# Five products after the last scan in PSUM banks of their own, and one list for the order of the end

### What does this kernel compute?

```
h = tok(x, positions)                        # 4 batches x 512 positions x 64
n = layernorm(h)
y1 = ssm_f(n)                                # per step: hs = hs*exp(dt*A) + dt*B*x ; y = sum_n hs*C
y2 = ssm_b(flip(layernorm(y1)*w + b))        # then y*silu(z) @ out_w.T + out_b
h = h + flip(y2) + gelu(conv3(n))
z = layernorm(h)
w = z @ wr + br                              # routing weight of each position
sel = the 255 positions with the largest w   # of 512
y = gelu(z @ w1 + b1) @ w2 + b2
out = h + z + where(sel, y * w, 0)
```

### Which lines change?

Five products, named in `OWN`, leave the two shared banks: the rank count, the second up product, the down product and the variance of unit 7 go to banks 0 to 3, and the down product of unit 6 to bank 4. Each has its own pair of semaphores, and waits once for the end of what used its bank during the scans. One list, `tail`, replaces the slots after the last scan, for units 7 and 6 together. The first half of unit 7's rank count now holds two of the four groups of comparisons instead of three. The down product of unit 6 is split in two halves, with the route product of unit 7 between them. VectorE does the last two readouts instead of three, and the sums of the last four states wait for one readout each instead of for a pair.

```diff
-LAST_READ = 3
+LAST_READ = 2
...
-    last_start = ((0, "gate"), (1, "ln3_center"), (1, "out_proj"), (2, "ln3_square"), (2, "h2"), (3, "ln3_var"),
-                  (4, "ln3_rstd"), (5, "ln3_out"), (6, "ffn_route"), (6, "residual"), (7, "ffn_up_a"), (7, "ffn_route_copy"),
-                  (8, "ffn_col"), (8, "ffn_col_copy"), (8, "ffn_table"), (8, "ffn_gelu_a"),
-                  *((9, f"ffn_rank{t}") for t in range(ST)), (9, "ffn_up_b"), (9, "ffn_gelu_b"),
-                  (11, "ffn_rank_a"), (11, "ffn_down_a"), (11, "ffn_rank_b"), (11, "ffn_mask"), (12, "ffn_down_b"), (12, "ffn_out"))
     ffn_before = ((-4, "ffn_route"), (-3, "ffn_route_copy"), (-2, "ffn_col"), (-1, "ffn_col_copy"), (-1, "ffn_up"),
-                  (-1, "ffn_gelu"), *((0, f"ffn_rank{t}") for t in range(ST)),
-                  (3, "ffn_rank_sum"), (3, "ffn_mask"), (4, "ffn_down"), (5, "ffn_out"))
+                  (-1, "ffn_gelu"))
+    last, before = UNITS - 1, UNITS - 2
+    tail = (("gate", last), ("ffn_rank0", before), ("ln3_center", last), ("ln3_square", last), ("out_proj", last),
+            ("ffn_rank1", before), ("ln3_var", last), ("ffn_rank2", before), ("ffn_rank3", before), ("h2", last),
+            ("ffn_rank_sum", before), ("ln3_rstd", last), ("ffn_down_a", before), ("ln3_out", last), ("ffn_mask", before),
+            ("ffn_route", last), ("residual", last), ("ffn_route_copy", last), ("ffn_down_b", before), ("ffn_col", last),
+            ("ffn_col_copy", last), ("ffn_table", last), ("ffn_out", before), ("ffn_up_a", last), ("ffn_up_b", last),
+            ("ffn_gelu_a", last), ("ffn_gelu_b", last), *((f"ffn_rank{t}", last) for t in range(ST)), ("ffn_rank_a", last),
+            ("ffn_down_a", last), ("ffn_rank_b", last), ("ffn_mask", last), ("ffn_down_b", last), ("ffn_out", last))
...
+OWN = (("rank", UNITS - 1), ("up1", UNITS - 1), ("y", UNITS - 1), ("v3", UNITS - 1), ("y", UNITS - 2))
...
+            def vacant(product, v):
+
+                if (product, v) not in OWN:
+                    if FILL[product, v] >= 2:
+                        pe.wait_ge(s_evac[FILL[product, v] % 2], FILL[product, v] // 2)
+                elif (product, v) == ("v3", UNITS - 1):
+                    pe.wait_ge(S["lasthc"], LAST_READ)
+                elif (product, v) == ("y", UNITS - 2):
+                    pe.wait_ge(s_drive, drives_until(UNITS * P_DIM - 1))
+                else:
+                    pe.wait_ge(s_state, UNITS * P_DIM)
+                return place(product, v)[0:2]
...
-                    for t in {"a": range(ST - 1), "b": range(ST - 1, ST), "m": range(ST)}[name[-1]]:
+                    for t in {"a": range(ST // 2), "b": range(ST // 2, ST), "m": range(ST)}[name[-1]]:
...
-                if g % 2 == 0:
-                    by_pool = UNITS * P_DIM - LAST_READ
-                    pe.wait_ge(s_hc, min(c + 2, by_pool))
-                    if c + 2 > by_pool:
-                        pe.wait_ge(S["lasthc"], c + 2 - by_pool)
+                by_pool = UNITS * P_DIM - LAST_READ
+                if c >= UNITS * P_DIM - G:
+                    if c < by_pool:
+                        pe.wait_ge(s_hc, c + 1)
+                    else:
+                        pe.wait_ge(S["lasthc"], c + 1 - by_pool)
+                elif g % 2 == 0:
+                    pe.wait_ge(s_hc, c + 2)
```

More of the change, by code:

```diff
@@ L162, in make_plan @@
             steps(v + 2, v, 14, *front_in)
-    steps(UNITS - 1, UNITS, 0, *last_start)
+    for i, (name, v) in enumerate(tail):
+        steps(v, UNITS, i, (0, name))
     steps(UNITS - 2, UNITS - 1, P_DIM, *ffn_before)
     slots = [(-1, s) for s in range(EARLY)] + [(u, s) for u in range(UNITS) for s in range(P_DIM)]
-    slots += [(UNITS, s) for s in range(32)]
+    slots += [(UNITS, s) for s in range(len(tail))]
     return plan, slots
@@ L245, in number_fills @@
             for product in SHARED_FILLS.get(name, []):
-                out[product, v] = k
-                k += 1
+                if (product, v) not in OWN:
+                    out[product, v] = k
+                    k += 1
     return out
@@ L391, in build, with place @@
         s_evac = [sem("s_evac0"), sem("s_evac1")]
+        s_own_fill = [sem(f"s_own_fill{i}") for i in range(len(OWN))]
+        s_own_evac = [sem(f"s_own_evac{i}") for i in range(len(OWN))]
+        def place(product, v):
+            if (product, v) in OWN:
+                i = OWN.index((product, v))
+                return bank[i], s_own_fill[i], s_own_evac[i]
+            k = FILL[product, v]
+            return shared[k % 2], s_fill[k % 2], s_evac[k % 2]
         def filled(eng, product, v):
-            eng.wait_ge(s_fill[FILL[product, v] % 2], FILL[product, v] // 2 + 1)
+            eng.wait_ge(place(product, v)[1], 1 if (product, v) in OWN else FILL[product, v] // 2 + 1)
         def evacuated(eng, product, v):
-            eng.wait_ge(s_evac[FILL[product, v] % 2], FILL[product, v] // 2 + 1)
+            eng.wait_ge(place(product, v)[2], 1 if (product, v) in OWN else FILL[product, v] // 2 + 1)
         names = ("rstd1 xn dtx rstd2 sc2 y1n cgelu h1c rstd3 xn3 hx "
@@ L644, in _ @@
             logit_columns()
+            def vacant(product, v):
+                if (product, v) not in OWN:
+                    if FILL[product, v] >= 2:
[7 more added lines that the diff above has]
+                return place(product, v)[0:2]
             def fill(product, v, rows, pairs):
-                k = FILL[product, v]
-                if k >= 2:
-                    pe.wait_ge(s_evac[k % 2], k // 2)
+                ps, full = vacant(product, v)
                 for i, (lhsT, rhs) in enumerate(pairs):
-                    last = mm(shared[k % 2][0:rows, 0:rhs.shape[-1]], lhsT, rhs, start=i == 0, stop=i == len(pairs) - 1)
-                last.then_inc(s_fill[k % 2], 1)
+                    last = mm(ps[0:rows, 0:rhs.shape[-1]], lhsT, rhs, start=i == 0, stop=i == len(pairs) - 1)
+                last.then_inc(full, 1)
             def small(name, v):
@@ L720, in small @@
                     evacuated(pe, "up0", v)
-                    k = FILL["y", v]
-                    pe.wait_ge(s_evac[k % 2], k // 2)
-                    mm(shared[k % 2][0:D, :], w128c("ffn_w2")[:, 0:D], ffh(v)[0], start=True, stop=False, skip_group_check=True)
+                    ps, full = vacant("y", v)
+                    mm(ps[0:D, :], w128c("ffn_w2")[:, 0:D], ffh(v)[0], start=True, stop=False, skip_group_check=True)
                 elif name == "ffn_down_b":
                     evacuated(pe, "up1", v)
-                    k = FILL["y", v]
-                    mm(shared[k % 2][0:D, :], w128c("ffn_w2")[:, D:2 * D], ffh(v)[1], start=False, stop=True,
-                       skip_group_check=True).then_inc(s_fill[k % 2], 1)
+                    ps, full, _ = place("y", v)
+                    mm(ps[0:D, :], w128c("ffn_w2")[:, D:2 * D], ffh(v)[1], start=False, stop=True,
+                       skip_group_check=True).then_inc(full, 1)
                 elif name in ("ffn_rank_a", "ffn_rank_b") or name == "ffn_rank_sum" and v == UNITS - 2:
-                    k = FILL["rank", v]
+                    ps, full, _ = place("rank", v)
                     if name != "ffn_rank_b":
-                        pe.wait_ge(s_evac[k % 2], k // 2)
-                    for t in {"a": range(ST - 1), "b": range(ST - 1, ST), "m": range(ST)}[name[-1]]:
+                        vacant("rank", v)
+                    for t in {"a": range(ST // 2), "b": range(ST // 2, ST), "m": range(ST)}[name[-1]]:
                         pe.wait_ge(S["rankbits"], ST * (v - UNITS + 2) + t + 1)
-                        mm(shared[k % 2][0:D, :], ones_bf, bits[t], start=t == 0, stop=False, skip_group_check=True)
-                        last = mm(shared[k % 2][0:D, t * 128:(t + 1) * 128], ones_bf, last_tie[:, t, :], start=False,
+                        mm(ps[0:D, :], ones_bf, bits[t], start=t == 0, stop=False, skip_group_check=True)
+                        last = mm(ps[0:D, t * 128:(t + 1) * 128], ones_bf, last_tie[:, t, :], start=False,
                                   stop=t == ST - 1, skip_group_check=True)
                     if name != "ffn_rank_a":
-                        last.then_inc(s_fill[k % 2], 1)
+                        last.then_inc(full, 1)
                 elif name == "ffn_rank_sum":
@@ L954, in read @@
             def read(product, v):
-                k = FILL[product, v]
                 filled(ve, product, v)
-                return shared[k % 2], s_evac[k % 2]
+                return place(product, v)[0::2]
             def small(name, v):
```

### What did one profiled run look like?

The page is one execution under the profiler, slowest core; times in us unless marked ns, Lnnn a source line. Parts: engine busy times, 40 slices in busy tenths (PEclk is TensorE's granted clock), DMA queues, the critical chain, the costliest instruction groups (busy, mean ns, idle before and its releaser), DMA issues. The chain is left out here.

```text
span 379.6 us, 3920 instructions
## 1 busy us (share of the span) xinstructions
PE 317.6 (84%) x971; PEld 90.1 (24%) x972; DVE 342.6 (90%) x456; ACT 313.5 (83%) x422; POOL 232.8 (61%) x192
## 2 busy tenths in 40 slices
PE   1978579597979999899899899849896897798975
PEld 1423223122322222222212212102211223122221
DVE  4899999999999879999999999969999896997863
ACT  5799999999999295996987978997977969597640
POOL 5100000020340668799999999999899999899220
PEclk9999969899989999999999999978999999999997
DMA  7500000000082247273283382571372562100000
GB/s 248 161 3 0 1 0 0 2 0 0 1 199 50 69 87 192 70 177 101 57 198 99 65 212 65 106 187 41 70 208 56 115 157 62 43 1 0 14 14 16
DMA packets 16790, 29.83 MB, mean 79 GB/s; under 512 B 3264, under 2 KB 3264, under 8 KB 16768
## 3 DMA queue, kind: packets, MB, share of 16 engines
q1 hardware_dynamic: 16768, 29.58, 32.0%
HBM read 3.88 MB, written 0.52 MB: 12 GB/s over the span
## 5 line engine op out<-in xcount | busy, mean ns | idle before, releaser
L1054 DVE TENSOR_TENSOR_SCAN turn<-bank,turn 128x512 f32<-128x512 f32 x128 | 153.9, 1216 | 11.6 <-ACT bank L1313 10.6
L1313 ACT ACTIVATE bank<-xd,neg_A 128x512 f32<-128x512 f32 x112 | 74.5, 682 | 15.3 <-DVE turn L1054 14.8
L1435 POOL TENSOR_TENSOR env<-turn,env 128x512 f32<-128x512 f32 x61 | 76.2, 1266 | 8.0 <-DVE turn L1054 5.4
L818 PE MATMUL bank<-env,amps 128*64 128x512 f32 x128 | 60.1, 623 | 4.2 <-DVE amps L951 4.2
L1381 POOL TENSOR_TENSOR xn<-hot,first_split 64x512 f32<-64x512 f32 x4 | 9.8, 2438 | 77.3 <-ACT first_split L1201 77.3
L1028 DVE TENSOR_TENSOR turn<-bank,amps 128x512 f32<-128x512 f32 x79 | 53.1, 672 | 2.9 <-PE bank L779 2.9
L1435 POOL TENSOR_TENSOR turn<-turn,amps 128x512 f32<-128x512 f32 x32 | 40.2, 1264 | 19.0 <-PE bank L818 14.2
L1435 POOL TENSOR_TENSOR turn<-turn,env 128x512 f32<-128x512 f32 x32 | 39.9, 1262 | 1.8 <-DVE turn L1054 1.0
L1165 ACT ACTIVATE env<-xd,neg_half 128x512 f32<-128x512 f32 x64 | 40.6, 712 | 0.2
L806 PE MATMUL bank<-env,const_sb 128*32 128x512 f32 x128 | 34.6, 619 | 4.1 <-POOL env L1435 3.6
L1064 DVE TENSOR_TENSOR env<-env,turn 128x2048 f32<-128x2048 f32 x16 | 36.2, 2289 | 0.1
(11 more groups left out here) (207 smaller groups left out, 486.4 us busy)
## 6 DMA issues: line engine op xcount, KB each, us to landing
env<-hid SPq DMA_DIRECT2D x96, 64.0 KB, 2.0
xd<-turn SPq DMA_DIRECT2D x24, 256.0 KB, 4.6
amps<-turn SPq DMA_DIRECT2D x24, 256.0 KB, 4.6
amps<-hid SPq DMA_DIRECT2D x32, 64.0 KB, 2.5
first_rest<-turn SPq DMA_DIRECT2D x8, 256.0 KB, 4.7
amps<-first_rest SPq DMA_DIRECT2D x4, 256.0 KB, 4.8
xd<-first_rest SPq DMA_DIRECT2D x4, 256.0 KB, 4.8
ids_sb<-ids SPq DMA_DIRECT2D x1, 768.0 KB, 6.4
```

The lines of the kernel that those rows point to most:

```text
L818: last = mm(field_ps[b % 2][0:D, :], amps[:, j, s, :], env[:, j % RE, s, :], start=t == 0 and s == 0, stop=t == ST - 1 and s == SCALES - 1)
L1054: v_.tensor_tensor_scan(state[c % RS], decay[c % RD][:, :], driven, 0.0, ALU.mult, ALU.add).then_inc(s_state, 1)
L1313: act(decay[c % RD][:, :], dt_rep[k % RP], ACT.Exp, scale=neg_A[:, v // BATCH, p:p + 1]).then_inc(s_decay, 1)
L1435: tt(hc[c % RH], state[c % RS], c_rep[k % RW], ALU.mult).then_inc(s_hc, 1)
```

### How fast was the old version?

| what | before |
| --- | --- |
| median time of 3 runs | 378.4 us (378.3 to 381.9) |
| the profiled execution's own time | 381.47 us |
| its span in the profile | 379.6 us |
| TensorE matmul busy | 317.6 us (84%) |
| VectorE busy | 342.6 us (90%) |
| ScalarE busy | 313.5 us (83%) |
| GpSimd busy | 232.8 us (61%) |
| mean granted TensorE clock | 0.966 of full |

### Did it help?

Run time went down by 1.2%.

The median went to 375.25 us (374.72 to 376.71, 4 launches), against 379.84 us (378.3 to 381.9, 4 launches) for the kernel before on the same occasion; the ratio is 0.9883, 95% interval [0.9843, 0.9923].

What follows compares the result with a forecast made beforehand. The prediction took latency along the waits between VectorE, TensorE and ScalarE after the last scan as the bound; 0.9 + 0.6 + 0.6 + 0.2 + 2.7 - 0.2 = 4.8 us saved gave 373.6 us, range 372.0 to 375.4.

Steps and rivals of the forecast that it cites:

- What bounds the tail: From last scan to final store: no engine full, waits alternate between VectorE, TensorE and ScalarE, so latency counts at every listed step.
- Readouts: After the last scan: three VectorE products (1.90 us) become two, saving 0.63, plus about half a sum; 0.9 us in all.
- Variance product: Unit 7's variance product waited 0.6 us for ScalarE's second read of its reused bank; its own bank removes that.
- mask behind the normalisation: The mask of the unit before pushed the last normalisation to 364.00; listing the mask behind it saves 0.6 us.
- Only half a down product ahead of the route product: Ahead of the route product stands only half the down product of the unit before; 0.2 us saved.
- the output product of the unit before in front of the comparisons: On VectorE this output product now precedes the comparisons, making them perhaps 0.2 us late.
- End: Own banks let both up products and the first down product run under the comparisons; 2.7 us saved after the last one.
- The strongest way to a slower kernel: Low clock over the tail's some 6 us of TensorE work: 6 lost against 4.8, 379.6 us; slower by over 1%: 0.04.

### Why was the prediction right, and where it was wrong?

The main cause: the serial chain after the last scan became shorter, 17.27 us against 22.49 from the last scan's end to the last addition's end in the two profiled executions. With TensorE at the high clock in both it is 3.66 us. With only the two readouts and the single waits of the sums the tail lost 0.69 us, with the five own banks on top of that 1.57, the largest part, with GpSimd's residual addition moved out of the way of the comparisons 0.62, and with the rest of the list and the split of the rank count 0.78. The other 1.56 us of the 5.22 is a low clock in the profiled execution of before: with two idle-filling products on TensorE and nothing else changed, the tail of the kernel before took 20.93 us. Each of these is read from one trace.

The forecast of 373.6 us (372.0 to 375.4) was in the right direction, with the measured 375.25 at the upper edge of its range. Point by point:

- *What bounds the tail.* That no engine is full there and that each step on the chain counts by its latency held: busy times stayed (VectorE 342.6 and 341.3 us), and the tail shrank.
- *Readouts, 0.9 us.* Mis-sized: 0.70 in the kernel after, 0.69 with this part alone. The forecast let the last readout set the gate. It is TensorE: the up products of the unit before end 0.54 us after the last scan (353.77 against 353.23), and four sums of 1.95 us in all stand right behind them.
- *Variance product, 0.6, and mask behind the normalisation, 0.6 us.* Right as a sum, 1.19 from gate to normalisation, and by luck: with the own banks alone, and the mask still ahead of the normalisation, 0.95 of it was there, and the list added 0.25. The forecast missed that the own banks also let the rank count of the unit before start 0.92 us earlier after the gate (3.50 and not 4.42), which brought its mask forward by 0.94, so that little was left for the list to win.
- *Only half a down product ahead of the route product, 0.2, and the output product of the unit before in front of the comparisons, -0.2.* Right: 0.27 from normalisation to route product, and -0.23 from there to the first comparison.
- *End, 2.7 us by own banks.* The stretch shrank by 2.67 us, but the step that explains it fell. The forecast read the first down product's 1.71 us as low clock and still put the whole wait down to the shared banks. With the clock high in the kernel before (the two idle-filling products added), the stretch from the last comparison to the second half of the down product was 1.62 us and not 3.19. With own banks and the old order it was 0.99 us, with the new order 0.52. So the banks gave 0.64, the order and the split 0.47, and the clock 1.57. Starting from the new order instead, the kernel after with rank, up and down products back in the shared banks lost only 0.54 us of tail: the new order puts both up products ahead of the rank count, and their banks are nearly read out by the time they are wanted.
- *Subtracting the sum from 378.4 us.* This made the forecast too low. The sum of the terms, 4.8 us, was read in an execution that took 381.47 us itself and held the low clock; 378.4 was the median of three launches, two of them at 378.3 and 378.4. Over 19 launches the median of before is 380.02 us, with eight above 380.3, and the measured difference of medians is 4.6 to 4.8 us. Of the quickest launches, 378.14 and 374.72 us, it is 3.4 us, near the 3.66 that the tails show at the high clock. That the sum lies so near the difference of the medians is in part luck: it holds 1.57 us of clock from one execution, and lacks the next point.
- *Not in the sum.* The comparisons took 3.08 us and not 3.71, because no addition of GpSimd was running when the first began. With own banks and the old order, exchanging GpSimd's two additions alone brought the first comparison from 0.88 to 0.29 us and the tail from 18.67 to 18.05.

The strongest way to a slower kernel, the low clock over the whole tail, did not come about: the granted clock of the kernel after is 1.00 from 340 to 371 us. The Trainium skill, in "TensorE: Matmul & The Clock Gate", section "What's actually happening", has TensorE's clock follow how busy the array has been of late. The trace of before agrees, with 0.50 from 371 to 374 us behind a gap of 2.26 us; an execution of the kernel with only the readouts and their sums changed had the same gap and kept 1.00, so the length of the gap alone does not decide it here.

What stays open: how often the kernel before falls to the low clock in its tail. One of the three traces with the old order and the shared banks (one of them with the filling products) shows it, and that was the longest execution of them. Open too is what the new order is worth without any own bank.

### What carries over to other kernels?

Take a saving and the time it is subtracted from out of the same execution: look at the granted clock over the stretch first, and price matmuls there by the rows at the high clock. In a serial tail, an own buffer and a better order can remove the same wait, as here (0.64 us for the banks at the end under the old order, 0.54 under the new), so neither may be credited with the whole of it before one is tried without the other. Look at which additions of GpSimd run when a chain of VectorE instructions starts, and move the ones that nobody waits for.

### What did the runs show of the hardware?

- With own banks and the old order, an addition of GpSimd under way (1.26 us, from 363.98) held up VectorE's first comparison, which took 0.88 us and ended within 0.1 us of it; with the additions exchanged and over, it took 0.29. The other way round, in the kernel after, an addition that began 0.15 us after the first comparison took 4.07 us and not 1.26, and ended 1.14 us after the last comparison. The Trainium skill, in "Trainium Architecture — The Big Picture", section "What this means for kernel authors", calls the port pair that VectorE and GpSimd share an exclusive lock and not a split of bandwidth; the traces agree, with 0.88 against 0.29 us and 4.07 against 1.26.
- The same gap of 2.26 us on TensorE was followed by a granted clock of 0.50 for some three microseconds in one execution of the kernel before, and by 1.00 in one of the kernel with only the readouts and their sums changed. The low clock cost 1.56 us, by a down product of 1.71 us and not 0.86 to 0.98, and by rank products in proportion (0.43 us and not 0.22).
- Launches of one kernel on one core spread over 4.6 us (378.14 to 382.72 in 19 of the kernel before), partly ahead of anything that was changed: in the traces of seven kernels the last scan ended between 352.83 and 354.74 us. Effects of 0.6 us were plain in the tails and did not show in the medians.
